# Decoder stage: one hidden-half copy moved from VectorE to ScalarE, and one fewer PSUM copy ahead of ScalarE's exponentials

## The diff under test

The second half of the hidden layer (D2, four operations of 128x128 per position) is copied out of PSUM with bias and ReLU by ScalarE, in the branch that D1 uses, and no longer by VectorE. In unit 4 ScalarE now takes two copies (T, D0) ahead of the exponentials and no longer three (T, D0 and the last K job, K3); K3's copy follows the exponentials. In unit 6 it takes T ahead of the exponentials, as before, and the new copy of D2 comes after them.

```
-        [("D2", 1, "dve"), ("X", None, "act")],
+        [("D2", 1, "act"), ("X", None, "act")],
...
-                    elif kind == "D2":
-                        for i in range(4):
-                            m = 4 * arg + i
-                            last = v.tensor_scalar(hid[:, m], o[:, i * P:(i + 1) * P], dm_cols[:, m:m + 1], 0.0, ALU.add, ALU.max)
...
                     if it % 2 == 0 and ca_unit(it):
-                        early = (0 if u == 6 else 2 if u == 4 else 1) + (jobs_in(it)[0][3] == "T")
+                        early = (u != 6) + (jobs_in(it)[0][3] == "T")
                         for b in jobs_in(it)[0:early]:
                             take(*b)
                         exponentials(*ca_unit(it))
```

## What the kernel has to compute

```
for layer in range(6):
    h = layer_norm(h + mha(h, h,   sa_w[layer], sa_b[layer], mask))   # 16 heads, 32 keys
    h = layer_norm(h + mha(h, ctx, ca_w[layer], ca_b[layer], None))   # 16 heads, 257 keys
    h = layer_norm(h + relu(h @ w1[layer] + b1[layer]) @ w2[layer] + b2[layer])   # 256 -> 1024 -> 256
x = x + h
```

## Baseline

| | before |
|---|---|
| median of 3 runs | 4223.71 us (4214.15 to 4228.31) |
| profiled execution | 4223.71 us |
| its span | 4221.9 us |
| TensorE (PE) busy | 3729.4 us (88%) |
| VectorE (DVE) busy | 2592.6 us (61%) |
| ScalarE (ACT) busy | 1752.1 us (41%) |
| GpSimd (POOL) busy | 737.5 us (17%) |
| mean granted clock of TensorE | 0.935 |

### One profiled run, no edit

One profiled execution on the slowest core, in us unless ns is written; L12 is line 12 of the kernel. 1 busy time (PEld: TensorE's weight loads), 2 busy tenths in 40 slices (PEclk: granted clock), 3 DMA queues, 4 the chain that ended last, 5 costly groups with the idle time before them and its releaser, 6 DMA issues. The chain is left out here.

```text
span 4221.9 us, 99175 instructions
## 1 busy us (share of the span) xinstructions
PE 3729.4 (88%) x40748; PEld 2831.1 (67%) x40748; DVE 2592.6 (61%) x5527; ACT 1752.1 (41%) x4787; POOL 737.5 (17%) x960
## 2 busy tenths in 40 slices
PE   7996895899999999999999996779588879889866
PEld 5775885677777777777777775568455579555535
DVE  4444212688888888888888875721267757256545
ACT  1221221344445454444544443212266736156522
POOL 1100101122222222222222231110211100000000
PEclk9998898999999999999999998879799989899977
DMA  5222287001101111101111100158544410000001
GB/s 175 92 68 61 90 303 249 33 22 53 61 32 49 55 37 48 61 29 51 56 32 49 55 22 23 29 191 299 172 141 155 137 36 1 27 31 31 11 4 49
DMA packets 141630, 329.30 MB, mean 78 GB/s; under 512 B 35512, under 2 KB 93304, under 8 KB 121984
## 3 DMA queue, kind: packets, MB, share of 16 engines
q1 hardware_dynamic: 138112, 314.57, 22.2%
q0 software_dynamic: 3072, 8.39, 0.6%
HBM read 286.98 MB, written 23.33 MB: 73 GB/s over the span
## 5 line engine op out<-in xcount | busy, mean ns | idle before, releaser
L2547 POOL TENSOR_TENSOR layers_probs<-layers_probs,layers_rates 128x512 f32<-128x512 f32 x384 | 399.5, 1061 | 868.4 <-DVE layers_rates L2470 868.4
L2574 ACT COPY layers_pT<-banks 128x512 f32<-128x512 f32 x384 | 225.7, 588 | 479.7 <-PE banks L2375 479.7
L2610 ACT ACTIVATE layers_probs<-banks,layers_negmax 128x256 f32<-128x256 f32 x768 | 353.6, 476 | 85.2 <-DVE layers_negmax L2462 85.1
L2304 PE MATMUL banks<-ctx_tiles,weights_a 128*128 128x512 f32 x768 | 364.9, 598 | 0.0
L2311 PE MATMUL banks<-weights_a,ctx_tiles 128*128 128x256 f32 x1536 | 363.2, 380 | 0.0
L2311 PEld LDWEIGHTS banks<-weights_a,ctx_tiles 128*128 128x128 f32 x1536 | 285.3, 191 | 75.5 <-issue 46.2
L2375 PE MATMUL banks<-const,layers_probs 128*128 128x128 f32 x1536 | 244.1, 282 | 3.2 <-POOL layers_probs L2547 3.2
L2375 PEld LDWEIGHTS banks<-const,layers_probs 128*128 128x128 f32 x1536 | 172.4, 142 | 106.8 <-issue 78.8
L2461 DVE TENSOR_REDUCE layers_negmax<-banks 128x4 f32<-128x1024 f32 x192 | 233.7, 1217 | 4.1 <-PE banks L2368 1.6
L2436 DVE COPY layers_V<-banks 128x512 f32<-128x512 f32 x192 | 132.3, 689 | 108.3 <-PE banks L2311 99.7
L2587 ACT ACTIVATE layers_KT<-banks,layers_key_bias 128x512 f32<-128x512 f32 x192 | 132.9, 692 | 155.4 <-PE banks L2304 155.2
(11 more groups left out here) (708 smaller groups left out, 8121.7 us busy)
## 6 DMA issues: line engine op xcount, KB each, us to landing
ctx_tiles<-ctx_rel SPq DMA_DIRECT2D x48, 1024.0 KB, 6.1
weights_a<-in_L_w SPq DMA_DIRECT2D x44, 1024.0 KB, 5.3
l2x_B<-positions SPq DMA_DIRECT2D x32, 1280.0 KB, 5.9
weights_b<-in_L_w SPq DMA_DIRECT2D x32, 1024.0 KB, 7.1
ctx_tiles<-in_ctx SPq DMA_DIRECT2D x16, 1028.0 KB, 5.0
weights_c<-in_L_w SPq DMA_DIRECT2D x16, 1024.0 KB, 7.0
weights_b<-in_L_xattn_w SPq DMA_DIRECT2D x12, 1024.0 KB, 7.4
l0x_key_rows<-in_ctx_rows SPq DMA_DIRECT2D x32, 256.0 KB, 2.7
```

Of the source, the lines that this page charges most:

```text
L2304: last = mm(o, ca_wk[:, c, m * P:(m + 1) * P], E.ctx[:, tile % 2, c, 2 * i * KW:2 * (i + 1) * KW], start=c == 0, stop=c == DC - 1)
L2547: nc.gpsimd.tensor_tensor(probs[:, cc, j // 2, at], probs[:, cc, j // 2, at], rates[:, cc, j // 2, at].unsqueeze(2).to_broadcast([P, 2, KW ...
L2574: nc.scalar.copy(pT[:, k % 4].rearrange("p t c x -> p (t c x)"), o).then_inc(s["evac_act"], 1)
L2610: a(probs[:, cc, j // 2, r], ps[:, r, 0:KW], ACT.Exp, bias=negmax[:, cc, j // 2, r:r + 1], accum_out=totals[:, cc, j // 2, r:r + 1]).then_ ...
```

## Measured

| | before | after |
|---|---|---|
| median | 4218.93 us (4213.06 to 4228.31, 4 runs) | 4269.80 us (4267.31 to 4278.87, 4 runs) |
| span of the profiled execution | 4221.9 us | 4272.7 us |
| first D1 copy to last D3 matmul (the decoder) | 1754.6 us (838.3 to 2592.9) | 1809.2 us (838.6 to 2647.8) |
| one step of the decoder's steady part | 37.69 us | 38.80 us |

What follows compares the result with a forecast made beforehand. TensorE, with no idle time in the decoder, was taken as the bound. About 1.0 us in some 47 full steps, 44 us with the lower stall, gave 4223.7 + 44 = 4268 us, range 4240 to 4290 us.

Steps and rivals of the forecast that it cites:

- TensorE sets the pace: Decoder: TensorE is busy for all of a 200 us stretch, VectorE for 165 and ScalarE for 98.
- D2's copy: Unit 6: on ScalarE behind the exponentials it ends at 1640.50, D3's second half starts about 1640.48; stall 0.1 to 0.3 us.
- The main cause: Unit 4: K3's copy, now after the exponentials, ends at 1631.89; V3, started at 1631.17 before, waits some 0.72 us.
- the restart: Unit 4: TensorE starting again after V3's wait, which brings the 0.72 us to about 0.8.
- The sum: About 1.0 us in each of some 47 full steps: 47 us at most, 44 with the lower stall, none won back.
- The other side: Relieved VectorE makes maxima early, exponentials and K3's copy precede V3, hidden waits vanish: 4212 us; faster by over 0.3%: 0.04.

## Afterwards

### Why the prediction was right, and where it was not

**What bounds the stage.** The prediction said that TensorE sets the pace in the decoder and that taking D2's copy, 1.13 us per step, from VectorE is worth nothing. Both hold: VectorE's work fell by 54.8 us, and it waits 2.17 us instead of 0.85 us for the exponentials of unit 6. The Trainium skill, Perfetto Trace Analysis, section Optimization Strategies, says that when the matmul engine is idle for other engines, those that block the critical path are to be made faster. The traces agree: before the change TensorE was busy for all of the 200 us stretch of the decoder, it had no idle time to give back, and taking work from VectorE gained nothing; after it the copies that blocked TensorE are the loss.

**The main cause.** The change is slower because TensorE waits for a PSUM bank whose copy was put behind ScalarE's exponentials. Said: the copy of K3, the last K projection of a step, put there, ends 0.72 us after V3, the last V projection and one ring of four banks further, needs the bank, and with the restart 0.8 us per step are lost. It is so, and it is most of the loss. With unit 4's order changed alone and D2 left on VectorE the kernel took 4255.9 us beside 4216.9 (ratio 1.0092 of the change's 1.0126), the decoder grew by 40.0 of 54.6 us, and V3 started 0.77 us late in 45 steps and needed 0.10 to 0.11 us more. With D2 on VectorE and K3's copy between the second and the third exponential, 1.0 us earlier, while the copies behind the exponentials stayed as late as in the change, the ratio was 1.0001 (0.9992 to 1.0011). So it is the bank that V3 waits for, not the order on ScalarE as such. The Trainium skill, PSUM — Partial Sum Buffer, section Summary: rules for kernel authors, says to evacuate promptly. The runs agree with it for K3 and show its measure: the two copies behind K3's, of the transposed exponentials (T) and of D1, came 0.6 us later against the first exponential at no cost, since TensorE did not need their banks yet.

**D2's copy.** Said: the second half of the hidden layer (D2), copied by ScalarE behind the exponentials, is out just as the second half of D3, the multiplication by w2, wants it, for a stall of 0.1 to 0.3 us per step. In ordinary steps it is 0.23 to 0.24 us. With D2 on ScalarE as the only change the kernel took 4237.1 us beside 4216.9 (1.0045), the decoder 17.1 us more.

**What was missed.** In the steps that have job X, a further job between D2 and D3 once per layer, the prediction counted D3's middle only. X moves D3 to the fourth place after D2, so D3 needs D2's bank and cannot start before D2's copy has ended; that costs about 1.1 us in each of five steps, 4.4 us more than the ordinary 0.23 would give. And the loss on V3 was set at 0.8 us, 0.72 us of lateness and some 0.1 us for the restart, where it came to 0.88: V3 started 0.05 us after the copy's end, and its series took 0.11 us longer.

**The sum.** Said: 44 to 47 us, none won back, for a forecast of 4268 us. By its own terms, 0.8 us and 0.1 to 0.3 us in 47 steps, the sum is 42 to 52 us, so 44 is not its lower end and 47 not its upper one. None was won back, and the decoder lost 54.6 us, more than said. That the forecast comes so near to the measured 4269.8 us is in good part luck, for two things stand against the terms that were too small. It started from a median of 4223.7 us, which with one more run is 4218.9. And the medians moved by only 50.9 us: in the profiled executions the part behind the decoder is shorter after the change, 1624.9 us against 1629.0, at a granted clock of 0.88 against 0.87. Nothing in that part was changed. The six profiles show two lengths there: 1628.5 to 1629.0 us in the kernel before and in those whose decoder grew by 17.1 us or not at all, and 1624.0 to 1624.9 us in the three whose decoder grew by 20.4, 40.0 and 54.6 us. Why is open.

**The other side.** The strongest case for faster was that VectorE, relieved, makes the maxima earlier, so that the exponentials and K3's copy come ahead of V3. It did not: the exponentials of unit 4 start 0.10 us ahead of D1 and started 0.09 us ahead of it before, and the wait for the maxima ahead of unit 6's is 1.05 us before and after (ScalarE's rows at 1637.41 and 1624.30 us). In unit 6 D2's copy had stood behind the maxima on VectorE (1637.57 us, the maxima's last row 1637.21), and what it leaves free is followed by the wait for the exponentials.

**A second miss, in the experiments.** I held that with D2 copied by ScalarE ahead of unit 6's exponentials, and K3 in its old place, the room behind the exponentials would take the delay. That kernel took 4236.0 us beside 4216.9 (1.0043). D3 no longer waited, but the exponentials came about 1.2 us later, VectorE waited 3.35 us for them (2.17 in the change), and its next maxima and the next exponentials came about 0.75 us late in turn. In the next step's unit 1 the second K job, K1, then waited for the bank of the first, K0, whose copy stands behind those exponentials: 0.41 us per step. This chain is read from the trace; no run took it apart.

### What to carry to other kernels

When TensorE is full and its outputs go round a small ring of PSUM banks, work moved between the copying engines can be free while a late copy is not (here 55 us of copies moved, and the loss came from where they ended): for each copy that moves, find the job one ring further in TensorE's list and set its start against the copy's new end. Put no long group of other work between a copy that is due and its deadline; splitting the group, with the copy in its middle, was here as good as putting the copy first. Do the sum for every shape of step, since one extra job in the list shifts which job waits for which bank.

### What the runs showed of the hardware

In these traces TensorE's wait for a bank costs a little more than the copy is late. K3's copy ended 0.72 us after V3's old start, V3 started 0.05 us after that, and V3's series then took 0.10 to 0.11 us longer, with the first matmul after such a wait shown as 483 ns long, where the longest of this line in the kernel before is 383 ns. A wait is also shown in two rows, at the weight load (0.80 us in the step shown) and at the matmul (0.61 us), and neither is the delay (0.77 + 0.11 us). A wait ahead of D3's second half made the merged row of D3 longer, 3.85 us for 3.62, and did not appear as TensorE's idle time ahead of it: it is seen in the distance of starts and in the weight load's wait.
